# Attention units reordered: queries in units three and four, keys late, maximum products ahead of the scores

## The edit

The projections of later queries stand in units 2 and 3 of every group on TensorE; those of the next entry's keys go from units 2 and 3 to units 6 and 7 of group 1, and their turning, swap, sum and rounding follow later. On VectorE the turns stand behind the maximum of their unit, on GpSimd the low parts ahead of the sum of theirs, and on TensorE the maximum product ahead of the scores.

```diff
-    HELD = ((2, 3, 6, 7), (1, 2, 5), (2, 3, 6, 7), (1, 2, 5))
+    HELD = ((2, 3, 6, 7), (1, 2, 6, 7), (2, 3, 6, 7), (1, 2, 5))
@@ def even_sums(g)
-        return 5 if g % 2 == 0 else 6
+        return 6 if g == 3 else 5
@@ sync
+                if g == 2 and not is_last(b):
+                    swap_keys(b + 1)
...
-                if g == 1 and not is_last(b):
-                    swap_keys(b + 1)
@@ gpsimd
+                    if u == (3 if g == 2 else 2) and rotates(b, g):
+                        lo_queries(s + 2, (g + 2) % KV, 0)
+                    if u == 4 and rotates(b, g):
+                        lo_queries(s + 2, (g + 2) % KV, 1)
                     if u == 5 and (past(b, 1) or g > 0):
                         output_lo(2 * s - 1, 1, (2 * g - 1) % OT)
+                    if u == 6 and g == 2 and not is_last(b):
+                        lo_keys(b + 1, 0)
+                    if u == 2 and g == 0 and past(b, 1):
+                        lo_keys(b, 1)
                     add_weights(s, u)
-                    if u == (3 if g == 2 else 2) and rotates(b, g):
-                        lo_queries(s + 2, (g + 2) % KV, 0)
...
-                    if u == 4 and g == 2 and not is_last(b):
-                        lo_keys(b + 1, 0)
-                    if u == (5 if g == 2 else 4) and rotates(b, g):
-                        lo_queries(s + 2, (g + 2) % KV, 1)
-                    if u == 1 and g == 0 and past(b, 1):
-                        lo_keys(b, 1)
@@ scalar
-                    if u == 2 and g == 2 and not is_last(b):
+                    if u == 4 and g == 2 and not is_last(b):
                         keys_hi(b + 1, 0)
...
-                    if u == (3 if g == 2 else 1) and rotates(b, g):
+                    if u == (2 if g == 2 else 1) and rotates(b, g):
                         queries_hi(s + 2, (g + 2) % KV, 0)
...
-                    if u == (4 if g == 2 else 3) and rotates(b, g):
+                    if u == 3 and rotates(b, g):
                         queries_hi(s + 2, (g + 2) % KV, 1)
@@ vector
-                    if g % 2 == 1 and u < 3:
-                        add_part(g, u + 1)
-                    if u == 7 and g % 2 == 0:
-                        add_part(g, 0)
-                    if u in (4, 5) and g != 1 and projects(b, g):
-                        turn_queries(s + 3, u - 4)
-                    if u == 7 and g == 1 and projects(b, g):
-                        turn_queries(s + 3, 0)
-                    if u == 0 and g == 2 and projects(b, 1):
-                        turn_queries(s + 2, 1)
-                    if u == 4 and g == 1 and not is_last(b):
+                    if u == 0 and g % 2 == 1:
+                        add_part(g, 1)
+                    if u == 0 and g == 2 and not is_last(b):
                         for n in range(2):
                             turn_keys(b + 1, n)
                     if (m := max_unit(b, g, u)):
                         maxima(*m)
-                    n = u - (2 if g == 2 else 0)
+                    if u in (0, 1) and g % 2 == 1:
+                        add_part(g, u + 2)
+                    if u == 6 and g % 2 == 0:
+                        add_part(g, 0)
+                    n = u - (1 if g == 2 else 0)
                     if n in (0, 1) and rotates(b, g):
                         sum_queries(s + 2, n)
-                    if (g, u) in ((2, 1), (3, 2)) and not is_last(b):
-                        sum_keys(b + 1, g - 2)
                     if u == 3 and (past(b, 1) or g > 0):
                         normalize(2 * s - 1, 1)
+                    if (g, u) in ((2, 3), (3, 2)) and not is_last(b):
+                        sum_keys(b + 1, g - 2)
+                    n = u - (3 if g % 2 == 1 else 4)
+                    if n in (0, 1) and projects(b, g):
+                        turn_queries(s + 3, n)
@@ tensor
-                    scores(b, g, u)
                     if (m := max_unit(b, g, u)):
                         maxima(*m)
+                    scores(b, g, u)
...
-                    if u in (2, 3) and g == 1 and nxt:
-                        if u == 2:
+                    if u in (2, 3) and projects(b, g):
+                        if u == 2 and g == 1:
                             pe.wait_ge(xt_in, XT_IN * (b + 2))
...
-                        keys(u - 2)
-                    n = u - (5 if g == 1 else 2)
-                    if n in (0, 1) and projects(b, g):
-                        queries_part(g, n)
+                        queries_part(g, u - 2)
+                    if u in (6, 7) and g == 1 and nxt:
+                        if u == 6:
                             for n in range(2):
+                                after_query(4 * b + 4, n)
+                        keys(u - 6)
...
-                    if u == even_sums(g) and g % 2 == 1:
+                    if u == even_sums(g) and g == 3:
                         row_sums(2 * s, s + 1 if nxt or g < KV - 1 else None)
...
-                    if u == even_sums(g) and g % 2 == 0:
-                        row_sums(2 * s, s + 1)
+                    if u == even_sums(g) and g < 3:
+                        row_sums(2 * s, s + 1 if nxt or g < KV - 1 else None)
```

More of the change, by code:

```diff
@@ L1447, in queries_part @@
                                 after_query(2, n)
-                        elif g == 1 and not is_last(b):
+                        elif g == 1:
+                            if past(b, 1):
+                                after_output(b - 1, 1, 2 + n)
+                            else:
+                                after_query(3, n)
+                        elif g == 2:
                             after_key(b + 1, n)
[L1450 to L1453, removed]
                         else:
```

## The computation

```python
xn = layernorm(x)                                  # x: 8 x 512 x 256
x + attention(xn, Wq, Wk, Wv, Wo) + ffn(xn, ...)
# attention: 16 query heads of 64, 4 key/value heads
q, k, v = xn @ Wq, xn @ Wk, xn @ Wv
q = q * cos + rotate_half(q) * sin                 # the same for k
attn = q @ k.T / sqrt(64) + slopes * rel
out = softmax(attn) @ v @ Wo
# ffn: the top half of the tokens by a router score goes through two layers with gelu
```

## The kernel as it stood

| | |
|---|---|
| Median of 3 runs | 1238.81 us (1237.36 to 1239.17) |
| Profiled execution, own time | 1238.04 us |
| Its span in the profile | 1236.2 us |
| Mean granted TensorE clock | 0.961 |
| Busy: TensorE (PE) | 1082.4 us, 88% |
| Busy: VectorE (DVE) | 883.5 us, 71% |
| Busy: GpSimd (POOL) | 745.4 us, 60% |
| Busy: ScalarE (ACT) | 559.2 us, 45% |

### Profiler output for the unedited kernel

One profiled execution on the slowest core, in us unless ns is written; L12 is line 12 of the kernel. 1 busy time (PEld: TensorE's weight loads), 2 busy tenths in 40 slices (PEclk: granted clock), 3 DMA queues, 4 the chain that ended last, 5 costly groups with the idle time before them and its releaser, 6 DMA issues.

```text
span 1236.2 us, 21210 instructions
## 1 busy us (share of the span) xinstructions
PE 1082.4 (88%) x6960; PEld 683.8 (55%) x6960; DVE 883.5 (71%) x2018; ACT 559.2 (45%) x819; POOL 745.4 (60%) x408
## 2 busy tenths in 40 slices
PE   4899986997999799969998799979997999699997
PEld 3899984444555465535564555445554555365554
DVE  7999967676677577676777677847775686777643
ACT  4555534443444335443544353424443454435444
POOL 3456653665576548574766476636765585647664
PEclk8999997998999899999999899989998999999999
DMA  5633234521142214110422023212331141202100
GB/s 186 198 120 122 104 106 142 146 52 35 37 119 65 58 35 120 51 52 17 123 74 61 17 64 107 68 34 52 103 85 35 35 120 51 69 17 68 37 2 18
DMA packets 62119, 92.85 MB, mean 75 GB/s; under 512 B 23266, under 2 KB 41060, under 8 KB 61548
## 3 DMA queue, kind: packets, MB, share of 16 engines
q1 hardware_dynamic: 62060, 92.16, 26.2%
HBM read 47.57 MB, written 16.78 MB: 52 GB/s over the span
## 4 chain that ended last, share of the span: by engine, by line
PE 47%; DVE 18%; issue 11%; POOL 5%; ACT 2%; DMA 1%; SPq 0%; DVEq 0%; POOLq 0%; ACTq 0%
PE a_bank_s L1361 12%; PE a_bank_o L1384 10%; DVE a_scanned L1146 7%; PE a_bank_f L1287 7%; PE a_bank_f L110 5%; PE a_bank_m L1330 4%; PE a_bank_d L1397 4%; PE a_bank_s L1371 3%; PE a_bank_f L1275 2%; DVE kept_work L1116 2%; ACT kept_qs L1066 2%; POOL a_psum L961 2%; DVE a_qsin L1111 2%; POOL a_q L936 1%; DVE a_bank_d L1165 1%
## 5 line engine op out<-in xcount | busy, mean ns | idle before, releaser
L1146 DVE CUSTOM_DVE_ANT_0 a_scanned<-a_bank_m,a_alibi 128x512 bf16<-128x512 f32 x502 | 325.5, 686 | 200.6 <-PE a_bank_m L1330 199.1
L1066 ACT ACTIVATE kept_qs<-a_bank_s 128x1024 f32<-128x1024 f32 x256 | 262.2, 1024 | 451.9 <-PE a_bank_s L1371 451.8
L961 POOL TENSOR_TENSOR a_psum<-a_psum,kept_qs 128x1024 f32<-128x1024 f32 x126 | 301.8, 2395 | 83.8 <-ACT kept_qs L1066 78.8
L957 POOL TENSOR_TENSOR a_psum<-kept_qs 128x1024 f32<-128x1024 f32 x64 | 152.8, 2387 | 281.4 <-PE a_bank_d L1397 160.5
L1384 PE MATMUL a_bank_o<-kept_qs,a_v 128*64 128x512 f32 x1024 | 254.6, 610 | 0.1
L1361 PE MATMUL a_bank_s<-a_q,a_k 64*128 64x512 f32 x1536 | 247.3, 427 | 2.7 <-ACT kept_qs L1066 0.9
L1361 PEld LDWEIGHTS a_bank_s<-a_q,a_k 64*128 64x128 f32 x1536 | 131.8, 188 | 129.7 <-issue 74.3
L1330 PE MATMUL a_bank_m<-a_k,a_q 64*128 64x512 f32 x502 | 110.0, 430 | 58.8 <-DVE a_mx L1146 57.1
L1384 PEld LDWEIGHTS a_bank_o<-kept_qs,a_v 128*64 128x64 f32 x1024 | 62.9, 136 | 117.8 <-issue 106.3
L1116 DVE TENSOR_TENSOR kept_work<-kept_work 128x512 f32<-128x512 f32 x62 | 102.4, 1653 | 5.1 <-DMA kept_work<-a_qsin 5.1
L1371 PE MATMUL a_bank_s<-a_qrow,a_krow 64*128 64x512 f32 x512 | 103.9, 398 | 0.0
(11 more groups left out here) (199 smaller groups left out, 1749.7 us busy)
## 6 DMA issues: line engine op xcount, KB each, us to landing
a_alibi<-in_alibi SPq DMA_DIRECT2D x32, 512.0 KB, 3.8
kept_work<-a_qsin SPq DMA_DIRECT2D x124, 128.0 KB, 2.3
kept_xT<-scratch_xt SPq DMA_DIRECT2D x16, 512.0 KB, 5.5
kept_xT<-scratch_xt SPq DMA_DIRECT2D x32, 256.0 KB, 6.2
kept_qs<-in_x SPq DMA_DIRECT2D x8, 512.0 KB, 4.2
scratch_xt<-kept_outs SPq DMA_DIRECT2D x8, 512.0 KB, 4.7
scratch_xt<-xTl SPq DMA_DIRECT2D x8, 512.0 KB, 5.4
scratch_res<-kept_acc SPq DMA_DIRECT2D x8, 512.0 KB, 3.1
```

The lines of the kernel that those rows point to most:

```text
L957: pool.tensor_tensor(psum[:], p[:, 0], p[:, 1], ALU.add).then_inc(psum_done, 1)
L961: pool.tensor_tensor(psum[:], psum[:], p[:, kt], ALU.add).then_inc(psum_done, 1)
L1066: act.activation(p[:, kt], bank_s[:], ACT.Exp).then_inc(exp_done, 1)
L1146: dve.tensor_tensor_reduce(out=scanned[:, j], in0=bank[:, j], in1=alibi[:, g % 2, i // TT, j], scale=1.0, scalar=LOWEST, op0=ALU.add, op1= ...
```

## On the chip

Run time went down by 7.7%.

| | before | after |
|---|---|---|
| Median | 1238.99 us (1237.36 to 1242.0, 4 runs) | 1143.59 us (1143.13 to 1146.17, 4 runs) |
| Ratio | | 0.9232, 95% interval 0.9209 to 0.9254 |
| Span of the profiled execution | 1236.2 us | 1142.1 us |
| Mean granted clock | 0.961 | 0.982 |

A forecast was written before the change was run, and what follows sets the result against it. TensorE was taken to bound the attention part, with one stall per batch entry. Two thirds of 70 us (46 us) plus some 10 us of transpose waits, less about 11 us of new waits, gave 45 us: 1194 us, between 1162 and 1232 us.

The forecast's parts named there:

- The way: The sign for the whole kernel: faster by over 0.2% at 0.87, within 0.2% at 0.04, slower at 0.09.
- What bounds the kernel: Attention part: TensorE sets the end, working 28 to 29 of 30 us except in one stretch per batch entry.
- The step that failed: Stalled stretch, once per batch entry: 6.7 us more idle and 3.3 us of clock, 10 us, seven times, 70 us.
- The cut to two thirds: Of the 70 us for the stalled stretches, only two thirds, 46 us, was expected as gain.
- 10 us less of transpose waits: TensorE's transpose waits, 30.6 us, partly in the stalls: half of the rest goes, some 10 us.
- 11 us more of new small waits: Turns and sums still crowd VectorE and GpSimd, so new small waits take back about 11 us.
- The turns behind the scans: On VectorE the query turn goes behind the scan in its unit; no size of its own was given.
- The maximum product ahead of the scores: On TensorE each maximum product starts first, so the scan the transpose needs runs under about 1.2 us of scores.
- The clock: In the stalled stretch the granted clock of 0.89 costs about 0.11 of 30 us, 3.3 us.
- The late keys: Before the next entry's first maximum product: TensorE stands 8 us, with 3.3 us of clock, seven times, 79 us; about 1246 us.

## Review

### Why the prediction was wrong

The prediction said about 1194 us, between 1162 and 1232; measured was 1143.59 us, below the range. The way was right and the size was half: 45 us forecast, 95 us measured.

**What bounds the kernel** (TensorE, with one long stall in each batch entry's third group of heads) was right. The units with that stall got 11.55 us shorter in each entry, some 81 us in seven, of the 95 us.

**The step that failed** is the pricing of that stall: "10 us, seven times, 70 us. I expect two thirds of it, 46 us". The cut to two thirds had no row behind it. The stall went nearly whole, 81 us in place of 46: 8.08 us of idle time in each entry, where the prediction had 6.7, and 3.47 us of faster work, where it had 3.3. The two smaller terms were 10 us less of transpose waits and 11 us more of new small waits, together 1 us the wrong way. The 11 us had no row behind them either, and outside the stall each entry got 1.9 us shorter, some 13 us in seven. New waits did appear, 0.58 us of idle time in the first group and 0.90 at the start of the third, but 1.15, 0.68 and 0.61 us ended close by. Without the cut to two thirds and without the 11 us the prediction's own terms give 70 and 10 us, a time near 1159 us, still 15 us above the measured one.

**The main cause** is that GpSimd's low part of the queries no longer stands behind a sum that waits for TensorE's row sums. The prediction read that VectorE waited 6.39 us for the low part and did not ask what GpSimd waited for. It was a ring: row sums 1.0 us, sum 2.36, low part 1.27, turn 1.3, scan 1.35, and only then the next maximum product, which left TensorE idle 5.27 us. With that one instruction moved in the kernel before, and nothing else, the time was 1189.93 us, 50 us less; put back behind the sum in the changed kernel, the time was 1183.47 us, 40 us more.

**The turns behind the scans** were named by the prediction but given no term. They are the second cause. In the kernel before, with the low part already moved, placing the third group's two turns behind the scans gave another 21 us (1168.87 us). The gains of single moves do not add up: the last turn of that group moved alone in the kernel before gave 28 us (1212.41 us), since the ring then has one unit more to run in, and with the low part moved there is no ring left to relieve. In the changed kernel putting all turns ahead of the scans cost 78 us (1221.94 us), as a turn in unit 3 then waits for the projection of the same unit. That is the price of this order with the query projections in their new place, and no share of the 95 us.

**The maximum product ahead of the scores** was to take half of the transpose waits that lie outside the stalls, 10 us. Of the 30.6 us of these waits 18.3 lay in the third group, so half of the rest was 6 us. They fell to 7.4 us in all. But with the scores put back ahead, the kernel took 1142.49 us, as much as the changed one: transposes waited 19.5 us and maximum products 8.5, in place of 7.4 and 22.0. This part of the change is worth nothing that can be measured.

**The clock** was priced at 3.3 us a stall, 23 us. Measured were 3.47 us in each entry, 24 us, so that term was right; what the prediction did with it was to cut it along with the stall. A stall that is gone returned its clock too.

**The late keys**, the strongest way to a slower time (8 us of standing before the next entry's first maximum product), did not come: the idle time from unit 5 to 6 of the third group, where that product stands, is 0 in the kernel after, and no wait of TensorE there is for the keys. Its sum, 79 us less 70 on 1239, gives 1248 us and not the 1246 that it states.

**What stays open.** From 1168.87 us, with the low part ahead and the third group's two turns behind in the kernel before, to 1143.59 us are 25 us, 3.5 us in each entry. They lie in the units from 4 to 5 of the third group (6.76 against 4.83 us) and in the stretch where keys and queries changed places, from unit 4 of the second group to unit 2 of the third (20.96 against 19.23 us). The first group as a whole gives nothing: its units 4 to 5 got shorter (5.05 against 4.34 us), its units 0 to 1 longer (2.52 against 3.85 us). The order of the turns does not explain it: with all turns ahead again in the changed kernel, the units 4 to 5 of the first and third groups still took 4.34 and 5.17 us. That leaves the late keys and the earlier queries with the sums and low parts that follow them. No run moved these alone, so this share is argued and not shown.

### What to carry to other kernels

When an engine waits long for a second one, look what the second was waiting for: if that chain leads back to the first engine, the stall is a ring, and one instruction moved ahead of the wait in the second engine's queue can end it whole. An instruction that only the next stage needs belongs behind the one that the bounding engine waits for, and ahead of any instruction that waits for the bounding engine. Such a stall, once its ring is seen, is priced at its full length and with the slow clock behind it. And a wait that left the list is not yet time won: here 17.4 us of waits for an output addition were gone by name, and 15.7 us stood in the same places under another.

### What the runs showed of the hardware

**VectorE beside GpSimd.** VectorE's sums of two SBUF tensors (`kept_work<-kept_work`) took 0.69 us where GpSimd was idle (as at 622.40 us of the kernel after), and up to 2.9 us beside it. Timeline of the kernel before:

```profile
663.03 2.38 POOL L957 TENSOR_TENSOR a_psum<-kept_qs 128x1024 f32<-128x1024 f32 x1 [3.27 <-PE a_bank_d L1397]
663.17 2.79 DVE L1132 TENSOR_TENSOR kept_work<-kept_work,a_vs 128x512 f32<-128x512 f32 x1
...
666.27 2.42 POOL L961 TENSOR_TENSOR a_psum<-a_psum,kept_qs 128x1024 f32<-128x1024 f32 x1 [0.86 <-ACT kept_qs L1066]
667.11 2.13 DVE L1116 TENSOR_TENSOR kept_work<-kept_work 128x512 f32<-128x512 f32 x1
```

Both end 0.55 us after GpSimd's instruction (663.17 + 2.79 against 663.03 + 2.38; 667.11 + 2.13 against 666.27 + 2.42): this fits a wait for its end and then a run of about the usual length. A turn product, which reads PSUM and one SBUF tensor, took its 0.68 us at 684.55 with a GpSimd sum under way. The other way round, in the kernel after:

```profile
630.28 0.68 DVE L1132 TENSOR_TENSOR kept_work<-kept_work,a_vs 128x512 f32<-128x512 f32 x1
630.29 2.90 POOL L961 TENSOR_TENSOR a_psum<-a_psum,kept_qs 128x1024 f32<-128x1024 f32 x1
```

VectorE was first by 0.01 us, kept its 0.68, and GpSimd's sum took 2.90 us in place of its mean of 2.41. The Trainium skill, "SBUF — State Buffer", section "SBUF: two separate sides", calls the port pair of the two engines an exclusive lock, held for the whole instruction by whichever starts first, for VectorE instructions with two SBUF inputs against GpSimd instructions that read SBUF; the trace agrees, with these numbers. It mattered less than it looks: from 280 us on these sums took 95.5 us in the kernel after and 120.4 us in that with the scores ahead, at the same time of the kernel.

**The clock is part of a stall's price, and it varies.** The granted clock was 1.00 or, behind the long stalls, 0.50, that is 2.4 and 1.2 GHz; values between are means of stretches that hold both. Not each wait was followed by it. In the kernel before, the six score products behind the transpose wait of 2.82 us took 0.96 us, the fast time. In the changed kernel with the turns put ahead, the clock fell behind a transpose wait of 2.35 us:

```profile
646.00:648.00 2.00, 1.66 (x10) 1.00 0.00 0
648.00:650.00 2.00, 0.00 (x0) 1.00 0.00 0
650.00:652.00 2.00, 1.99 (x11) 0.69 0.44 131
652.00:654.00 2.00, 2.00 (x6) 0.50 0.41 137
```

The changed kernel with the low part put back took between 1176.89 us (mean clock 0.974) and 1185.97 us (0.970), a scatter of 0.8%, and the changed kernel itself 1143.13 to 1146.17 us, 0.3%. But the kernel with the scores ahead, in which TensorE from 330 us on never waits longer than 2.6 us, scattered by 0.9% (1138.77 to 1149.15 us), so the scatter is not that of long stalls alone. Whether the clock makes it is not shown.
